# First cross attention: output rows 0 to 3 and the value matrix's return among its last tiles, VectorE alone subtracting there, maxima later in the slot, query split in halves

**Profiler page.** The page is one execution under the profiler, slowest core; times in us unless marked ns, Lnnn a source line. Parts: engine busy times, 40 slices in busy tenths (PEclk is TensorE's granted clock), DMA queues, the critical chain, the costliest instruction groups (busy, mean ns, idle before and its releaser), DMA issues.

```text
span 2670.5 us, 54340 instructions
## 1 busy us (share of the span) xinstructions
PE 2442.6 (91%) x16666; PEld 1685.0 (63%) x16666; DVE 1985.4 (74%) x2978; ACT 1650.9 (62%) x4973; POOL 1793.2 (67%) x979
## 2 busy tenths in 40 slices
PE   6898999999999999999997888789999999999798
PEld 4566767777777777777774666445555555555555
DVE  4355898888888888888888456658788787887554
ACT  3334766676666666667664213269888888888411
POOL 1044788888888888888887121478889888888200
PEclk9699999999999999999999999789999999999899
DMA  4001000000000000000001200010000000000200
GB/s 145 0 32 33 15 24 19 24 18 24 18 24 18 24 21 21 25 18 24 15 13 41 74 9 1 0 49 19 19 16 19 20 18 18 19 17 5 75 4 11
DMA packets 51488, 66.10 MB, mean 25 GB/s; under 512 B 4852, under 2 KB 48312, under 8 KB 49720
## 3 DMA queue, kind: packets, MB, share of 16 engines
q1 hardware_dynamic: 51224, 62.79, 7.8%
HBM read 58.85 MB, written 3.93 MB: 24 GB/s over the span
## 4 chain that ended last, share of the span: by engine, by line
PE 71%; DVE 13%; issue 6%; ACT 6%; POOL 2%; DMA 1%; DVEq 1%; SPq 0%; ACTq 0%; POOLq 0%
PE PS L752 10%; PE PS L680 8%; PE PS L682 8%; PE PS L681 8%; PE PS L789 8%; PE PS L564 5%; PE PS L814 3%; PE PS L1129 3%; PE PS L768 3%; PE PS L743 2%; DVE big L1707 2%; PE PS L879 2%; PE PS L734 2%; DVE ssr L1667 2%; DVE big L1774 2%
## 5 line engine op out<-in xcount | busy, mean ns | idle before, releaser
L2206 POOL TENSOR_TENSOR rkr<-ssr,nhalf 125x16 f32<-125x16 f32 x192 | 647.2, 3387 | 99.4 <-DVE ssr L1758 99.3
L2189 POOL TENSOR_TENSOR rkr<-vek,nhalf 125x16 f32<-125x16 f32 x192 | 596.1, 3105 | 17.7 <-issue 1.8
L680 PE MATMUL PS<-w_hi,c_hi 128*125 128x512 f32 x960 | 491.5, 512 | 15.7 <-ACT c_hi L1312 9.0
L1667 DVE TENSOR_REDUCE ssr<-big 125x4 f32<-125x512 f32 x448 | 297.2, 681 | 176.3 <-ACT big L1264 173.1
L682 PE MATMUL PS<-w_hi,c_lo 128*125 128x512 f32 x960 | 380.9, 397 | 0.0
L681 PE MATMUL PS<-w_lo,c_hi 128*125 128x512 f32 x960 | 380.5, 396 | 0.0
L1270 ACT ACTIVATE xT<-PS 125x128 f32<-125x128 f32 x640 | 181.9, 284 | 248.5 <-PE PS L682 247.0
L1264 ACT ACTIVATE big<-PS 125x512 f32<-125x512 f32 x448 | 273.4, 616 | 95.9 <-DVE ssr L1667 94.7
L752 PE MATMUL PS<-big,keyT 128*125 (+3 forms) x768 | 325.1, 546 | 0.5 <-ACT big L1299 0.5
L1696 DVE TENSOR_TENSOR big<-big 125x896 f32<-125x896 f32 (+1 forms) x264 | 289.3, 1096 | 15.1 <-ACT big L1299 10.2
L1326 ACT ACTIVATE big<-big 125x896 f32<-125x896 f32 (+1 forms) x288 | 275.8, 958 | 18.2 <-DVE big L1774 13.9
(11 more groups left out here) (289 smaller groups left out, 5169.9 us busy)
## 6 DMA issues: line engine op xcount, KB each, us to landing
big<-in_ctxT_dram SPq DMA_DIRECT2D x128, 187.5 KB, 2.4
big<-in_ctx_dram SPq DMA_DIRECT2D x64, 187.5 KB
big<-in_w_dram SPq DMA_DIRECT2D x1, 2560.0 KB, 10.5
big<-in_wq_x_dram SPq DMA_DIRECT2D x1, 2048.0 KB, 8.2
big<-in_wo_x_dram SPq DMA_DIRECT2D x1, 2048.0 KB, 16.9
vo_out<-vo SPq DMA_DIRECT2D x1, 2048.0 KB, 6.3
vo<-vo_out SPq DMA_DIRECT2D x1, 2048.0 KB, 7.8
big<-in_factors_dram SPq DMA_DIRECT2D x1, 2048.0 KB, 8.6
```

The lines of the kernel that those rows point to most:

```text
L680: pe.matmul(out, l_hi, r_hi, start=True, stop=False)
L1667: dve.tensor_reduce(ssr[0:CR, t % 2, 4 * n:4 * n + 4], sqr[0:CR, (sum(SUMS[:t]) + i) % 2, :].rearrange("p (h d) -> p h d", h=4), AX.X, ALU ...
L2189: pool.tensor_tensor(rkr[0:CR, t % 6, :], vek[0:CR, t % 2, :], nhalf[0:CR, 0:H], ALU.pow)\
L2206: pool.tensor_tensor(rkr[0:n_rows, t % 6, :], ssr[0:n_rows, t % 2, :], nhalf[0:n_rows, 0:H], ALU.pow)\
```

**Timings so far.**

| what | value |
|---|---|
| measured time, median of 3 (range) | 2675.64 us (2667.78 to 2678.22) |
| profiled execution, own time | 2672.32 us |
| span of the profiled execution | 2670.5 us |
| mean granted TensorE clock | 0.970 |
| busy, share of span: PE, DVE, ACT, POOL | 91%, 74%, 62%, 67% |
| loop of the first cross attention, 232 to 1436 us: PE, DVE, ACT, POOL busy | 1144.18, 1013.39, 816.84, 996.07 us |
| drain and output rows, 1436 to 1586 us: PE, DVE, ACT, POOL busy | 125.77, 80.70, 32.81, 48.28 us |

**Reference program.**

```python
x = x + _L0_attn_ref(_layernorm(x), ...)
x = x + _L0_xattn_ref(_layernorm(x), ctx_1024, Wq, Wk, Wv, Wo, gq, gk)
x = x + _L0_ffn_ref(_layernorm(x), factors, bias)
x = x + _L1_attn_ref(_layernorm(x), ...)
x = x + _L1_xattn_ref(_layernorm(x), ctx_1024, ...)
x = x + _L1_ffn_ref(_layernorm(x), ...)

def _L0_xattn_ref(hidden_states, encoder_hidden_states, Wq, Wk, Wv, Wo, gq, gk):
    q = (hidden_states @ Wq).reshape(B, Sq, H, D)
    k = (encoder_hidden_states @ Wk).reshape(B, Skv, H, D)
    v = (encoder_hidden_states @ Wv).reshape(B, Skv, H, D)
    q = rmsnorm(q, gq)
    k = rmsnorm(k, gk)
    scores = jnp.einsum('bqhd,bkhd->bhqk', q, k) * scale
    attn = jax.nn.softmax(scores, axis=-1)
    out = jnp.einsum('bhqk,bkhd->bqhd', attn, v)
    return out.reshape(B, Sq, H * D) @ Wo
```

**Modification.** On TensorE and VectorE the maxima's transposes and reductions move behind the score passes and the scaling of their slot. The split of the query into high and low parts is made, and waited for, in two halves. In the last batch VectorE subtracts the whole width. The value matrix comes back in four pieces, the last behind the context rows' last part; output rows 0, 1 and 2 are multiplied in the drain's slots 14, 18 and 21, staged by ScalarE alone two slots earlier and added by VectorE two slots later. Row 3 is staged by ScalarE alone too, and multiplied first behind the drain.

```diff
@@
 ROWS_AT, MIX_AT = (0, 1, 3, 5), (2, 4, 6, 7)
+EARLY = {14: 0, 18: 1, 21: 2}
 DIFF = (4 * S, W * 2)
@@
         OTs = take(G, H, R)
+        take = region(C0, CREG)
+        OTe = [take(H, R), take(H, R)]
@@
         act_whi, dve_wlo = sem("act_whi"), sem("dve_wlo")
-        act_chi, dve_clo, act_qhi, dve_qlo = step("act_chi"), step("dve_clo"), step("act_qhi"), step("dve_qlo")
+        act_chi, dve_clo, act_qhi, dve_qlo = step("act_chi"), step("dve_clo"), step("act_qhi", 2), step("dve_qlo", 2)
         pe_kp, act_sq, dve_ss = step("pe_kp"), step("act_sq"), step("dve_ss")
@@
                 if X == 0:
-                    for b in (B - 2, B - 1):
-                        for c in range(CT // CHUNK):
-                            next_rows(b, c)
+                    for c in range(CT // CHUNK):
+                        next_rows(B - 2, c)
+                    for c in range(CT // CHUNK - 1):
+                        next_rows(B - 1, c)
+                    sp.wait_ge(sp_vo, 16)
+                    for n in range(RING - CT):
+                        last = (B - 1) * CT - (RING - CT) + n
+                        if n == RING - CT - 1:
+                            next_rows(B - 1, CT // CHUNK - 1)
+                        wait(sp, pe_pv, last)
+                        wait(sp, dve_sum, last)
+                        at = slice(n * 2 * W, (n + 1) * 2 * W)
+                        sp.dma_start(v_flat[:, at], vo_out[:, at]).then_inc(sp_vo, 16)
 ...
             context(0)
-            sp.wait_ge(sp_vo, 16)
-            wait(sp, dve_sum, (B - 1) * CT - 1)
-            sp.dma_start(vo[:, :, :].rearrange("p h d -> p (h d)"), vo_out).then_inc(sp_vo, 16)
             wait(sp, dve_ot, B - 1)
@@
                 K = b * CT + t
-                if t == 0:
-                    wait(pe, act_qhi, b)
-                    wait(pe, dve_qlo, b)
                 wait(pe, dve_t, K - 1)
                 for m in range(2):
+                    if t == 0:
+                        pe.wait_ge(dve_qlo.sem, dve_qlo.done(b) - 1 + m)
                     ins = three_passes(PS[0:CR, 2 + m, 0:W], tile_of(t, CR), (q_hi[:, m, :], q_lo[:, m, :]))
@@
+            def output_rows(j):
+                s, g = divmod(j, G)
+                wait(pe, act_ots, j)
+                if j >= 4:
+                    wait(pe, pool_ots, j - 4)
+                if s:
+                    wait(pe, dve_x, NT + 2 * ROWS_AT[s - 1] + g)
+                ot = OTe[j // 3] if j < 4 else OTs[:, g]
+                project([ot[:, h, :] for h in range(H)], [vo[:, h, :] for h in range(H)], None, 2 + g)
             def cross_attention(X):
@@
                         keys_1T(*tile_at(first, u, KEY + 2)[:2])
-                    if turn is not None:
-                        maxima_T(X, turn)
                     if spread is not None:
@@
                         scores_1(*score[:2])
+                    if turn is not None:
+                        maxima_T(X, turn)
                     if X == 1 and shared is not None:
                         sums_to_heads(shared)
+                    if X == 0 and isinstance(first, int) and first == B and u in EARLY:
+                        if EARLY[u] == 0:
+                            pe.wait_ge(sp_vo, 16 + 16 * (RING - CT))
+                        output_rows(EARLY[u])
@@
             cross_attention(0)
-            def output_rows(j):
-                s, g = divmod(j, G)
-                wait(pe, act_ots, j)
-                wait(pe, pool_ots, j)
-                if s:
-                    wait(pe, dve_x, NT + 2 * ROWS_AT[s - 1] + g)
-                project([OTs[:, g, h, :] for h in range(H)], [vo[:, h, :] for h in range(H)], None, 2 + g)
@@
-            pe.wait_ge(sp_vo, 32)
-            output_rows(0)
-            output_rows(1)
-            output_rows(2)
+            output_rows(3)
             norm_T((0, 1), 2 * NT)
-            output_rows(3)
             pe.wait_ge(dve_setup, 4)
@@
                 act.sem_inc(act_beat, 1)
-                act.copy(q_hi[:, :, :], Qall[:, b]).then_inc(act_qhi.sem, 1)
+                for m in range(2):
+                    act.copy(q_hi[:, m, :], Qall[:, b, m]).then_inc(act_qhi.sem, 1)
 ...
                 K = (X * B + b) * CT + t
-                if X == 0:
+                if X == 0 and not (isinstance(b, int) and b == B - 1):
                     wait(act, pool_d, K)
@@
                     act.copy(un, PS[:, 4, 0:QW]).then_inc(act_un.sem, 1)
+            def stage_early(j):
+                if j == 0:
+                    wait(act, dve_ss, B * sum(SUMS) - 1)
+                    wait(act, dve_clo, B * (CT // CHUNK) - 1)
+                elif j == 3:
+                    wait(act, pe_pv, B * CT - 1)
+                if j:
+                    wait(act, pe_y, NT + j - 1)
+                wait(act, dve_ot, 2 * j + 1)
+                for n in range(2):
+                    ins = act.copy(OTe[j // 3][:, :, n * S:(n + 1) * S], Qall[:, 2 * j + n].rearrange("p m (h s) -> p (m h) s", h=HM))
+                ins.then_inc(act_ots.sem, 1)
@@
                         keep_outputs(X, value[0])
+                    if X == 0 and isinstance(first, int) and first == B and u + 2 in EARLY:
+                        stage_early(EARLY[u + 2])
@@
                 g = j % G
-                if j < G:
+                if j < 4 + G:
                     wait(act, dve_ot, B - 1)
@@
             cross_attention(0)
-            for j in range(4):
-                stage_outputs(j)
-            norm_T((0, 1), 2 * NT, to=xT_mix)
+            stage_early(3)
             stage_outputs(4)
             stage_outputs(5)
+            norm_T((0, 1), 2 * NT, to=xT_mix)
+            wait(act, pe_y, NT + 3)
             act.wait_ge(sp_wx1, 9 * 16)
@@
             def split_queries(b):
-                wait(dve, act_qhi, b)
-                dve.tensor_tensor(q_lo[:, :, :], Qall[:, b], q_hi[:, :, :].bitcast(F32), ALU.subtract)\
-                   .then_inc(dve_qlo.sem, 1)
+                for m in range(2):
+                    dve.wait_ge(act_qhi.sem, act_qhi.done(b) - 1 + m)
+                    dve.tensor_tensor(q_lo[:, m, :], Qall[:, b, m], q_hi[:, m, :].bitcast(F32), ALU.subtract)\
+                       .then_inc(dve_qlo.sem, 1)
@@
                 wait(dve, dve_mxr, K)
-                s = score_tile(X, k)[0:rows_in(X, t), 0:DIFF[X]]
-                dve.tensor_tensor(s, s, Mb[0:rows_in(X, t), 0:DIFF[X]], ALU.subtract).then_inc(dve_d.sem, 1)
+                n = 2 * W if isinstance(b, int) and b == B - 1 else DIFF[X]
+                s = score_tile(X, k)[0:rows_in(X, t), 0:n]
+                dve.tensor_tensor(s, s, Mb[0:rows_in(X, t), 0:n], ALU.subtract).then_inc(dve_d.sem, 1)
+            def row_added(j):
+                s = j // G
+                wait(dve, pe_y, NT + 2 * (ROWS_AT[s] - s) + j)
+                dve.tensor_tensor(x[0:R, j, :], x[0:R, j, :], PS[0:R, 2 + j % G, 0:D], ALU.add).then_inc(dve_x.sem, 1)
@@
                         key_sums(key[0], key[1])
-                    if turn is not None:
-                        maxima(X * B + turn)
                     if X == 0 and summed is not None:
@@
                         scores(*score)
+                    if turn is not None:
+                        maxima(X * B + turn)
+                    if X == 0 and score:
                         running_maximum(X, *score)
@@
                             running_maximum(X, *score)
+                    if X == 0 and isinstance(first, int) and first == B and u - 2 in EARLY:
+                        row_added(EARLY[u - 2])
                     if done is not None and X == 0:
@@
-                add_rows((G * s, G * s + 1), NT + 2 * (ROWS_AT[s] - s), banks=(2, 3))
+                for j in (G * s, G * s + 1):
+                    row_added(j)
@@
-            rows_added(0)
             mix_norm(0)
+            row_added(3)
             dve.wait_ge(sp_fac, 16)
@@
             centre(wq_x1.rearrange("p k n -> p (k n)"), KC * H, 4)
-            rows_added(1)
             mix_norm(1)
@@
                         key_norms_1(key[0], key[1])
-                    if X == 0 and less:
+                    if X == 0 and less and not (isinstance(less[0], int) and less[0] == B - 1):
                         less_maximum(*less)
@@
                 g = j % G
-                if j < G:
+                if j < 4 + G:
                     wait(pool, dve_ot, B - 1)
@@
             cross_attention(0)
-            for j in range(4):
-                stage_outputs(j)
             norm((0, 1), 2 * NT, 1e-5)
@@
             wait(pool, act_ots, NT - 1)
-            wait(pool, pool_ots, NT - 1)
+            wait(pool, pool_ots, NT - 1 - 4)
             clear_self(10)
```

**Predicted.** TensorE was taken to bound the first cross attention's loop. Gains of 17 us there, 3 us in the second cross attention and 16 us in the drain sum to 36 us, from 2675.6 to 2640 us, range 2622 to 2660.

**Effect.** The edit saved 0.5% of the run time.

| | before | after |
|---|---|---|
| measured time, median | 2672.1 us (8 runs, 2665.81 to 2678.31) | 2657.94 us (8 runs, 2649.61 to 2664.98) |
| ratio, 95% interval | | 0.995 (0.9932 to 0.9968) |
| span of the profiled execution | 2670.5 us | 2654.7 us |
| mean granted clock | 0.970 | 0.971 |

The change made the kernel 14.2 us faster; 36 us were forecast. The time lies 2 us inside the upper end of the range (2660), but the gain is less than half of the forecast one. Single executions of either kernel spread over 12 to 15 us, so the stages are compared by marks in the traces: the first and last time that TensorE transposes the maxima in each cross attention, and VectorE's last mixing addition between them. Every number is a difference of two start times, of one profiled execution each.

A forecast was written before the change was run, and what follows sets the result against it.

The forecast's parts named there:

- Later transposes of the maxima: First cross attention's loop: moved behind the score passes, they save about 17 of TensorE's 23 us of waiting.
- Halving the query split: First cross attention's loop: claimed to remove no wait that the forecast saw, so no gain was counted.
- The second cross attention: It gets the same order of the maxima as the first; forecast to win 3 us.
- The drain with the output rows: End of the first cross attention, output rows and mixing: 23.5 + 3 - 5 - 5, about 16 us won.
- Rows 0 to 2 leave the place behind the drain: Output rows in front of row 3, 23.46 us, move into the drain: 23.5 us won.
- Row 3: Output row behind the drain: staged by ScalarE ahead of the last division, 3 us earlier.
- TensorE's last product in the drain: TensorE's last tile in the drain was to end near 1484.5 instead of 1479.7: 5 us given back.
- The sum of 42 us of work: TensorE in the drain, from 1442 on: 12 tiles at up to 1.8 us and three rows at 6.9 us.
- The wait for the factors: Mixing must wait for the factors' reduction, 4.41 us on VectorE behind row 3's addition: 5 us given back.
- GpSimd's subtractions slow VectorE: Drain: adds take 2.50 us beside them, 1.08 without; VectorE alone needs about 28 us, not more than before.
- The strongest rival: Later maxima delay the loop's spreading 2 us more per batch than saved, late subtractions stretch the drain: 2690 us; slower 0.04.

**Why the prediction failed: right side, size more than double.**

The change was forecast to bring 36 us and brought 14.2 (2672.1 to 2657.94 us, ratio 0.995, interval 0.9932 to 0.9968). Marks in the traces (TensorE's first and last transposes of the maxima in each cross attention, VectorE's last mixing addition between them) account for it: the first cross attention became 16.3 us shorter, the drain with the output rows and mixing (the drain stretch) only 5.7 us, and the part from there to the second cross attention's last transposes 8.5 us longer. Against the forecast of 17, 16 and 3 us won, 11.5 us are missing in the last and 10.3 us in the drain stretch. **The main cause of the shortfall is that the later maxima, good for the first cross attention, cost in the second one (916.4 us, and 907.7 with TensorE's transposes put back), and that moving the output rows bought nothing that VectorE's lone subtraction had not already bought (drain stretch 142.6 us with the rows moved, 138.4 without).**

1. *Later transposes of the maxima were to save 17 of 23 us of TensorE's waiting in the first cross attention.* Right. Between the first and last transposes 16.3 us went; with the orders and the query split of before put back they returned (1124.3 us). TensorE's wait for VectorE's last maximum, 1.65 us a batch, vanished. The later maxima and the halved split were not separated.

2. *Halving the query split was judged to remove no wait.* True of the kernel before; but the transposes, moved behind the score passes, no longer stand in front of a batch's first scores, which need the split query. A wait of 0.24 us a batch for its low part (3.3 us in 14) appeared. How long it would be with the whole split wasn't tried.

3. *The second cross attention was to win 3 us.* This is the largest miss: it lost 8.5. There the transposes had stood ahead of the score products, and VectorE, which reduces the maxima before its next normalisation of keys, met them after 0.9 us of waiting; behind the score products it waited 1.5 us at a time, 19.1 us in 13 batches against 12.0, and TensorE, which waits for VectorE's keys, stood idle for them 38.3 us instead of 34.1. That shows 4 of the lost us; which waits make up the others stays open. With both halves of the order put back the stretch took 907.2 us instead of 916.4; with TensorE's transposes alone put back it took 907.7. So the transposes' place makes the whole loss, and the late reductions make none. The forecast took a wait's place in the first attention for its place in the second, without a row from there.

4. *The drain with the output rows was to win 16 us.* It won 5.7. Its terms:
   - Rows 0 to 2 leave the place behind the drain, forecast 23.5 us: the rows there took 8.9 us instead of 31.5, so 22.6 us went. Row 3 begins 4.0 us nearer to the drain's last product (6.2 us behind it instead of 10.3; forecast 3).
   - TensorE's last product in the drain was to come 5 us later after the last transposes; it came 12 us later (54.7 against 42.7 us). This is the term that was mis-sized most. The sum of 42 us of work held only the last batch's tiles and three rows, from the first subtraction on and without a gap. But the column sums and the spreading of the batch before (1.6 and 1.7 us) stand among them, and TensorE idled three times, 4.4 us together, before the first output row began 19 us behind the transposes. From there on it had no gap.
   - The wait for the factors was forecast at 5 us and took 5.3 (1489.51 to 1494.77), for the reason given: the reduction of 4.3 us stands behind row 3's addition. Putting it ahead would win only about 1 us, since the transfer of the factors starts only after the last division (1480.04 us, 8.8 us to landing).
   - Not forecast at all: the clock. TensorE, idle 4.2 us in that wait, was granted 0.5 (1.2 GHz) behind it, and mixing and row 4 took 13.9 us instead of 10.2. With the idle time filled by 8 unused products the clock stayed at 1.0 and they took 10.3 us. Row 3 also met half clock behind 2.7 us of idle time and took 8.86 us instead of 6.91, but that is hardly a new cost: before, the first of the moved rows had met it there, 9.5 us against 6.9 for the second. The Trainium skill's page "TensorE: Matmul & The Clock Gate", Part 1, says that an idle TensorE falls to half its clock; on that, the trace agrees.
   - Together: 22.6 and 4.0 us won, 12.0, 5.3 and 3.7 us lost, so 5.6 us of the measured 5.7.

5. *GpSimd's subtractions slow VectorE, and VectorE alone loses nothing.* Right, and underrated: the forecast gave it no term of its own. With this part alone put into the kernel before, the time fell to 2660.99 us (0.9966, interval 0.9952 to 0.998) and the drain stretch by 9.9 us, more than the changed kernel's 5.7, as adds took 1.08 us instead of 2.50 and the drain's last product came 8.2 us sooner. Against that kernel the moved rows then only exchange 23 us behind the drain for 20 us inside it (last product 54.7 against 34.5 us behind the transposes) and a wait for the factors. The Trainium skill's page "SBUF — State Buffer", section "Who interferes with whom", says that a VectorE instruction with two inputs in SBUF contends with a GpSimd instruction that reads SBUF. The trace agrees in so far as such adds were longer by 1.4 us while GpSimd worked.

The strongest rival (later maxima hold up the first loop's spreading step and late subtractions stretch the drain, 2690 us) had one true part: late transposes of the maxima did cost, but in the second cross attention, where it had not looked.

The parts that won were not run together: late maxima in the first cross attention only, VectorE alone subtracting in the last batch, the rows left behind the drain. From the stretches above they would bring 16.3 + 9.9, about 26 us; that is an estimate.

**What to carry to other kernels.**

When one helper orders two stages, price the reorder in each from that stage's own waits: taking an engine's wait away can lengthen its partner's. Before moving work into idle time, look for the next thing behind it that does not move (here a transfer that starts only with the last division and the reduction behind it), and count the clock lost in the idle time that the move creates. Try the small part of a compound change alone; here one narrow edit was worth more in its stretch than the whole.

**What the runs showed of the hardware.**

TensorE was granted half clock (0.50) from 1492 to 1502 us, from within a wait of 4.2 us to 7.6 us behind its end, so the wait cost 3.7 us again; unused products put into it, which add work, took that back. Beside GpSimd's subtractions VectorE's adds of 125x896 took 2.50 us instead of 1.08, and without GpSimd the same drain ended 8.2 us sooner though VectorE had the whole width to subtract. And executions of the same untouched first part differ by 9 us: the first transposes came at 307.3 us where the granted clock from 60 to 100 us was 1.00, and at 316.6 us where it was 0.84, so a difference of that size between two kernels' single executions says nothing about a change further on.
